# Attention masks as 1 + ln(count) in destination rows, and a table of turned counts

## The chip, the cores and the metric

The kernel runs on one core of a Trainium2 chip, in one launch. The metric is the device time of that core in microseconds, from the start of the program to its end. The core has five engines with instruction streams of their own (PE or TensorE, DVE or VectorE, ACT or ScalarE, POOL or GpSimd, SP or SyncE) and 16 DMA engines that move data between its SBUF and the device memory.

## The reference

A graph of 3125 nodes with 96 features and 103,125 edges (in the code NT = 25 tiles of 128 nodes, padded to NP = 3200) runs through four residual steps, each followed by a layer norm:

```python
# three layers of graph attention (4 heads of 24)
h = (x @ W).reshape(N, H, C)
e = leaky_relu(alpha_s[src] + alpha_d[dst], 0.2)
ex = exp(e - segment_max(e, dst)[dst])
out = segment_sum(h[src] * (ex / segment_sum(ex, dst)[dst])[:, :, None], dst) + b
x = relu(out)
...
pooled = segment_sum(feature[src], dst) + (1.0 + eps[0]) * feature     # neighbour sum, then two matmuls
...
scores = clip(einsum('ehd,ehd->eh', q, k), -10.0, 10.0)                # dot attention; rows = src, cols = dst
w = exp(scores) / segment_sum(exp(scores), rows)[rows]
res = segment_sum(w[:, :, None] * v, rows)
...
msg = relu(x[src] + edge_attr @ We + be)                               # edge messages, then two matmuls
```

## The kernel before

The edges are not walked one by one. `begin` scatters them into two dense tables of 3200 x 3200 u16 counts in device memory (`counts0`, `counts1`; together they say how many edges lead from a source, the row, to a destination, the column), while it also sorts the edges for the last step. From then on the attentions and the neighbour sum are dense work over tiles of 128, weighted with the counts. A block is BT = 5 destination tiles, BW = 640 nodes; there are NB = 5 blocks. The stages follow one another with all engines meeting between them.

`make_edge_rows` (the tables stage) takes 25 strips of 128 sources. DVE adds the two halves into f32 (L648), ACT's queue stores them as `totals`, PE turns the strip (625 transposes, L637), DVE takes min(count, 1) into bf16 (L660), and ACT's queue stores these as `edge_rows`, rows of destinations.

`gat_project` and `source_rows` project the nodes for an attention layer. DVE and POOL find a shift (`shift`, a reduction over all partitions, L571) which makes the source part positive; `src_row` then holds (1 - 0.2) times the shifted source part, alike in all partitions, for each head.

`gat_attend` is one layer. For a block of destinations, the maximum over the edges of each destination comes first: 40 maxima a block (5 tiles, 4 heads, 2 halves of the row, L903), each a product of `edge` (bf16) with `src_row` and a running maximum with an accumulator. For block 0 they run before everything (the opening of the layer); those of block j + 1 are spread over the units of block j (`max_at`, every 2.25 units). `columns` makes three numbers for each destination and head from them. Then 100 units a block follow: a unit is one source tile for one head. The units are grouped in runs (`RUN_TILES` = 9, 8, 8 source tiles, for each of 4 heads; 12 runs a block). While the units of one run are worked on, the logit rows of the next run are made, five pieces (one for each destination tile) of 1152 or 1024 sources: pieces 0 and 1 by DVE in one pass (L925, tensor_scalar add, max), pieces 2 to 4 by ACT in two (L986 relu, L994 add); in the last block DVE makes all five. A unit: PE turns its five 128 x 128 logit tiles into PSUM (L1064, two buffers), ACT takes the exp into `prob` (L1017), DVE multiplies with the counts of the tile (L970, `cnt`, 11 buffers loaded from `totals`), and PE adds up the values of two units at a time, four units later (LAG = 4, L1050, 8 matmuls a pair). At a block's end ACT copies the sums (L1005), PE turns them (L1033) and DVE divides (`output`, L937 to L943). POOL scatters sorted edges beside all this for about half of each layer.

`gin_pool` (the neighbour sum) multiplies x with the counts of `totals`, 500 matmuls (L1136), five loads of five tiles for each block, and one PSUM buffer, which DVE has to empty (L1149) between blocks.

`dot_attend` takes, for each block of rows and each source tile s, four heads of scores (L1415, L1418), the exp on ACT (L1460), the clip on DVE (L1474, 1280 elements, two heads at once), the product with counts on DVE (L1476) and the values on PE (L1436). The rows there are sources, and `totals` has them the wrong way round, so PE turns five 128 x 128 tiles of counts for each s (`turn_counts`, L1405) between scores 1 and 2 of the tile before, and ACT copies them to SBUF (L1454).

All waits are semaphores written out by hand; an engine works off its instructions strictly in the order of the program.

## Time and profile before

| | us |
|---|---|
| median of 3 runs (7421.5 to 7442.3) | 7439.0 |
| the profiled execution | 7440.9 |
| its span in the profile | 7439.1 |
| stage up to the tables (`begin`) | 0 to 1739 |
| tables | 1739 to 2013 |
| attention layer 0: opening, steady part | 2013 to 2106, 2106 to 2945 |
| layers 1 and 2: opening, steady part | 90, 837 and 91, 836 |
| projections between layers | 43 and 42 |
| neighbour sum | 4911 to 5063 |
| dot attention | 5255 to 5940 |
| edge messages | 5955 to 7370 |

The stages' borders are read from the first and last instructions of each; between them lie layer norms and the two-layer networks. An instruction's time is its own duration; start to start is less, since the next instruction of an engine begins while the last one ends. "Idle before" is the time in which the engine stood still in front of a group, and behind the arrow what it waited for.

### The profile page before, as it was taken

The numbers are of one execution on the slowest core, as the hardware profiler recorded it, in microseconds if no ns is written. First come the engines' busy times: TensorE is split into PE (matmuls) and PEld (weight loads), VectorE is DVE, ScalarE is ACT, GpSimd is POOL, SyncE is SP. The second block draws the span as 40 slices with busy tenths as digits, with TensorE's granted clock in tenths as the row PEclk, the third lists the DMA queues.
The fourth block names the chain that finished last, engine by engine and source line by source line (L and its number), as shares of the span: only waits on it lengthen the run. The fifth ranks groups of instructions, "written<-read, shape, count | busy, mean of one in ns | idle before, by whom it ended". The sixth has DMA issues, their size and how long they took to land. (4 is left out here: it accounts for less than half of the span.)

```text
span 7439.1 us, 67208 instructions
## 1 busy us (share of the span) xinstructions
PE 4058.4 (55%) x23558; PEld 2347.0 (32%) x23559; DVE 4450.0 (60%) x5590; ACT 2828.2 (38%) x3801; POOL 3486.2 (47%) x2716
## 2 busy tenths in 40 slices
PE   2111111112357779477794777886899835455444
PEld 1111111102334445244452444443333323233333
DVE  1434443234699997899997999934788812121113
ACT  1000000000068885488863888713766501111111
POOL 1887888882188600788006880000000055655562
PEclk6555555556689999799997999987889866666666
DMA  9122222227822221322212322251211121111111
GB/s 310 0 7 21 20 16 0 0 0 254 334 80 84 79 67 40 92 85 84 73 53 67 88 88 79 59 194 33 71 54 63 36 48 41 41 39 41 40 43 23
DMA packets 348629, 529.77 MB, mean 71 GB/s; under 512 B 172653, under 2 KB 202507, under 8 KB 341006
## 3 DMA queue, kind: packets, MB, share of 16 engines
q1 hardware_dynamic: 150686, 393.12, 16.4%
q0 software_dynamic: 174720, 69.73, 8.8%
q10 hardware_dynamic: 22896, 62.67, 2.1%
q8 instruction: 191, 3.13, 0.2%
q14 instruction: 136, 1.11, 0.1%
HBM read 390.42 MB, written 134.88 MB: 71 GB/s over the span
## 5 line engine op out<-in xcount | busy, mean ns | idle before, releaser
L316 POOL DMA_INDIRECT counts<-plcell_add,plcell_slot x806 | 1303.1, 1617 | 400.3 <-issue 237.3
L1558 POOL DMA_INDIRECT emxg<-xtab,emsrc x832 | 804.7, 967 | 560.2 <-DVE emsrc L1600 304.3
L986 ACT ACTIVATE ga0logit<-src_row,ga0cols 128x1024 f32<-128x1024 f32 (+1 forms) x144 | 170.0, 1182 | 2042.7 <-DVE ga0cols L917 2042.7
L399 DVE TENSOR_REDUCE plnlow<-plsame 128x13 f32<-128x1664 bf16 x62 | 117.0, 1888 | 1013.2 <-DMA counts<-plcell_add,plcell_slot 1013.2
L332 PE MATMUL plrows<-ident,plcell 128*128 128x128 f32 x806 | 185.8, 421 | 937.4 <-DVE plsame L391 936.5
L1549 POOL IOTA emlocal_id<- 128x128 f32 x1 | 0.2, 236 | 1478.6 <-issue 1478.6
L1643 PE MATMUL emps_m<-emwe,emfeatT 128*128 128x384 f32 x416 | 288.2, 789 | 690.2 <-issue 433.8
L1610 DVE TENSOR_TENSOR emsame<-emlocal_id,emrow 128x512 f32<-128x512 f32 x208 | 144.1, 693 | 698.1 <-DMA plbase_row<-slot_base 486.9
L1582 ACT ACTIVATE emfeatT<-emps_f 128x128 f32<-128x128 f32 x208 | 57.7, 277 | 1214.0 <-DMA ga2edge<-edge_rows 637.4
L332 PEld LDWEIGHTS plrows<-ident,plcell 128*128 128x128 f32 x806 | 161.5, 224 | 970.4 <-DVE plsame L391 969.4
L1017 ACT ACTIVATE ga0prob<-ga0psE,ga0src_fifth 128x640 f32<-128x640 f32 x500 | 386.7, 794 | 165.9 <-PE ga0psE L1064 153.1
L1017 ACT ACTIVATE ga1prob<-ga1psE,ga1src_fifth 128x640 f32<-128x640 f32 x500 | 386.7, 794 | 163.5 <-PE ga1psE L1064 150.1
L1017 ACT ACTIVATE ga2prob<-ga2psE,ga2src_fifth 128x640 f32<-128x640 f32 x500 | 386.7, 794 | 163.1 <-PE ga2psE L1064 151.1
L761 POOL DMA_INDIRECT sorted_edges<-ga1sstage,ga1sslot x273 | 398.1, 1458 | 82.8 <-issue 76.8
L761 POOL DMA_INDIRECT sorted_edges<-ga0sstage,ga0sslot x273 | 397.3, 1455 | 82.8 <-issue 76.8
L1064 PE MATMUL ga0psE<-ident,ga0logit 128*128 128x128 f32 x2500 | 349.1, 283 | 156.4 <-ACT ga0logit L994 107.4
L1064 PE MATMUL ga2psE<-ident,ga2logit 128*128 128x128 f32 x2500 | 348.7, 283 | 143.2 <-ACT ga2logit L994 93.8
L1064 PE MATMUL ga1psE<-ident,ga1logit 128*128 128x128 f32 x2500 | 346.9, 282 | 144.2 <-ACT ga1logit L994 94.7
L1460 ACT ACTIVATE dotwork<-dotpsS 128x640 f32<-128x640 f32 x500 | 350.5, 704 | 194.8 <-PE dotpsS L1418 189.0
L761 POOL DMA_INDIRECT sorted_edges<-ga2sstage,ga2sslot x260 | 381.7, 1468 | 78.8 <-issue 73.2
L970 DVE SCALAR_TENSOR_TENSOR ga0prob<-ga0prob,ga0cnt 128x640 f32<-128x640 f32 x500 | 396.0, 825 | 30.6 <-ACT ga0prob L1017 27.4
L970 DVE SCALAR_TENSOR_TENSOR ga2prob<-ga2prob,ga2cnt 128x640 f32<-128x640 f32 x500 | 396.7, 826 | 28.8 <-ACT ga2prob L1017 25.9
(348 smaller groups left out, 10123.3 us busy)
## 6 DMA issues: line engine op xcount, KB each, us to landing
counts<-plzeros SPq DMA_DIRECT2D x32, 1250.0 KB
erhalf<-counts SPq DMA_DIRECT2D x50, 800.0 KB, 10.0
totals<-ercnt ACTq DMA_DIRECT2D x25, 1600.0 KB
ga0cnt<-totals SPq DMA_DIRECT2D x125, 320.0 KB
ga1cnt<-totals SPq DMA_DIRECT2D x125, 320.0 KB
ga2cnt<-totals SPq DMA_DIRECT2D x125, 320.0 KB
gincnt<-totals SPq DMA_DIRECT2D x25, 1600.0 KB, 9.0
dotraw<-totals SPq DMA_DIRECT2D x25, 1600.0 KB, 6.7
```

The source lines that it names most:

```text
L316: nc.gpsimd.indirect_dma_start(counts[t % 2][:, :], bass.IndirectOffsetOnAxis(ap=cell_slot[:, g % 2, j:j + 1], axis=0), cell_add[:, g % 2, ...
L332: last = nc.tensor.transpose(rows[:, j * P:(j + 1) * P], cell[:, g * G + j:g * G + j + 1].to_broadcast([P, P]), ident[:])
L399: step(nc.vector.reduce_sum(nlow[:], same[:], axis=AX.X))
L761: nc.gpsimd.indirect_dma_start(edges["sorted"][:, :], bass.IndirectOffsetOnAxis(ap=slot[:, t:t + 1], axis=0), stage[:, k, t - i * G, :], N ...
L970: nc.vector.scalar_tensor_tensor(p, p, BIG, cnt[:, i % C_BUFS_GAT, :], ALU.min, ALU.mult).then_inc(prob_ready, 1)
L986: nc.scalar.activation(logit[:, r % 2, q, 0:width], src_row[:, h, first:first + width], ACT.Relu, bias=cols[:, j % 2, 2, q, h:h + 1]).then ...
L1017: nc.scalar.activation(prob[:, u % P_BUFS, :], psE[:, u % 2, 0:BW], ACT.Exp, bias=src_fifth[:, tile(r, t), h:h + 1]).then_inc(exp_ready, 1)
L1064: last = nc.tensor.transpose(psE[:, u % 2, q * P:(q + 1) * P], logit[:, r % 2, q, t * P:(t + 1) * P], ident[:])
L1460: nc.scalar.activation(work[:, s % W_BUFS, h, :].rearrange("p (f c) -> p f c", f=2), psS[:, h % 2, :, 0:HW], ACT.Exp).then_inc(exp_ready, 1)
L1558: nc.gpsimd.indirect_dma_start(xg[:, h, t, :], None, xtab[:, :], bass.IndirectOffsetOnAxis(ap=src[:, h, t:t + 1], axis=0)).then_inc(gather ...
L1610: nc.vector.tensor_tensor(same[:, v % 2, :, :], local_id[:].unsqueeze(1).to_broadcast([P, CT, P]), row[:, g % ROWS, lo:lo + CT, ED:ED + 1] ...
L1643: nc.tensor.matmul(ps_m[:, v % 2, 0:CT * D], featT[:, v % 2, :], we[:].rearrange("p t d -> p (t d)"), start=True, stop=True).then_inc(pre_ ...
```

## The change

Two tables replace `totals` and `edge_rows`, both f32 in rows of destinations: `turned_counts`, and `log_counts` with 1 + ln(count), or a very large negative number where there is no edge. The attention layers take them in the place of the 0/1 rows and of the products: `near` (for the maxima, now an add and a maximum, 1600 wide, f32) and `mask` (for the logits). A logit piece is now made in two steps, on all five pieces of a run: a bias pass (mask + destination bias, by ACT; in the last block pieces 2, 3 and 4 by DVE) and a finishing pass on DVE, (src_row max least) + piece. The products with counts are gone, and values wait for the exp alone. Buffers: 5 of `prob` (7), LAG 3 (4), 6 of `mask` (in place of 11 `cnt`). The shift, its reduction on POOL and two of six column steps are dropped. In `make_tables` ACT evaluates Ln from PSUM and copies the turned counts, DVE adds the halves and cleans up the logs, and all loads and stores are issued by SP. The neighbour sum loads the two u16 halves and adds them on DVE, in a ring of three pieces with two PSUM buffers. The dot attention loads `turned_counts` directly; its transposes, copies and PSUM step are gone, and SP waits for DVE's products before it reloads a buffer.

```diff
-        cnt = sb("cnt", [P, RING, NP])
-        half = sb("half", [P, RING, 2, NP], u16)
-        sign = sb("sign", [P, NT, BW], bf16)
+        half = sb("half", [P, RING, 2, BT, BW], u16)
+        cnt = sb("cnt", [P, OUTS, BT, BW])
+        flipped = sb("flipped", [P, OUTS, BT, BW])
+        logs = sb("logs", [P, OUTS, BT, BW])
...
+                    sp.wait_ge(copied, BT * (n + 1))
+                    sp.dma_start(to(turned_counts), flipped[:, n % OUTS]).then_inc(flipped_stored[n % OUTS], 16)
+                    sp.wait_ge(logs_made, n + 1)
+                    sp.dma_start(to(log_counts), logs[:, n % OUTS]).then_inc(logs_stored[n % OUTS], 16)
...
+                        nc.scalar.activation(logs[:, n % OUTS, q, :], ps[:, u % 3, 0:BW], ACT.Ln, bias=tiny[:, 0:1], scale=math.e).then_inc(log_made, 1)
+                        nc.scalar.activation(flipped[:, n % OUTS, q, :], ps[:, u % 3, 0:BW], ACT.Copy).then_inc(copied, 1)
...
+                    nc.vector.scalar_tensor_tensor(logs[:, n % OUTS], logs[:, n % OUTS], FAR, logs[:, n % OUTS], ALU.mult, ALU.min).then_inc(logs_made, 1)
...
-            nc.gpsimd.partition_all_reduce(shift[:], neg[:], P, bass.bass_isa.ReduceOp.max).then_inc(shifted, 1)
...
-        dve_tiles = lambda r: (0, 1, 2, 3, 4) if r >= (NB - 1) * RUNS else (0, 1)
+        BIAS_AT = (0, 1, 3, 4, 5)
+        MASK_AT = (1, 2, 4, 5, 6)
+        dve_tiles = lambda r: (2, 3, 4) if r >= (NB - 1) * RUNS else ()
...
-                    nc.vector.tensor_tensor_reduce(out=unused[:, 0:width], in0=edge[:, f, 0:width], in1=src_row[:, h, half], scale=1.0, scalar=0.0,
-                                                   op0=ALU.mult, op1=ALU.max, accum_out=top[:, q, h, f:f + 1]).then_inc(max_done, 1)
+                    nc.vector.tensor_tensor_reduce(out=unused[:], in0=near[:, f, :], in1=src_row[:, h, f * HALF:(f + 1) * HALF], scale=1.0, scalar=LOWEST,
+                                                   op0=ALU.add, op1=ALU.max, accum_out=top[:, q, h, f:f + 1]).then_inc(max_done, 1)
...
+                    nc.vector.scalar_tensor_tensor(part, src_row[:, h, first:first + width], least[:, j * BT + q, h:h + 1], part, ALU.max, ALU.add).then_inc(logit_ready, 1)
...
-                    dve.wait_ge(exp_ready, u + 1)
-                    p = prob[:, u % P_BUFS, :]
-                    nc.vector.scalar_tensor_tensor(p, p, BIG, cnt[:, i % C_BUFS_GAT, :], ALU.min, ALU.mult).then_inc(prob_ready, 1)
+                        for q in range(BT):
+                            if t == BIAS_AT[q] and q in dve_tiles(r + 1):
+                                add_bias(r + 1, q)
+                            if t == MASK_AT[q]:
+                                finish_logit(r + 1, q)
...
+                    nc.scalar.activation(logit[:, r % 2, q, 0:width], mask[:, k, 0:width], ACT.Identity, bias=dst_bias[:, j % 2, q, h:h + 1]).then_inc(act_biased, 1)
...
-                        for q in range(BT):
-                            last = nc.tensor.transpose(flatC[:, q * P:(q + 1) * P], raw[:, n % RING, q, (s % BT) * P:(s % BT + 1) * P], ident[:])
-                        last.then_inc(c_turned, 1)
...
-                                nc.scalar.activation(cnt[:, t % C_BUFS, :], flatC[:, 0:BW], ACT.Copy).then_inc(c_kept, 1)
```

Three places show how the instructions stand. VectorE in the second attention layer (ga1), while the units of an early run of a block are worked on; before:

```order
L903 ISA ga1unused,ga1top<-ga1edge,src_row 128x1600
L903 ISA ga1top 128x1
L970 SCALAR_TENSOR_TENSOR ga1prob<-ga1prob,ga1cnt 128x640 x2
L903 ISA ga1unused,ga1top<-ga1edge,src_row 128x1600
L903 ISA ga1top 128x1
L925 TENSOR_SCALAR ga1logit<-src_row,ga1cols 128x1152
L970 SCALAR_TENSOR_TENSOR ga1prob<-ga1prob,ga1cnt 128x640 x2
L903 ISA ga1unused,ga1top<-ga1edge,src_row 128x1600
L903 ISA ga1top 128x1
L925 TENSOR_SCALAR ga1logit<-src_row,ga1cols 128x1152
L970 SCALAR_TENSOR_TENSOR ga1prob<-ga1prob,ga1cnt 128x640 x2
```

and now (`ISA` rows are a maximum and the reading of its accumulator):

```order
L902 ISA ga1unused,ga1top<-ga1near,src_row 128x1600
L902 ISA ga1top 128x1
L934 SCALAR_TENSOR_TENSOR ga1logit<-src_row,ga1least,ga1logit 128x1152
L902 ISA ga1unused,ga1top<-ga1near,src_row 128x1600
L902 ISA ga1top 128x1
L934 SCALAR_TENSOR_TENSOR ga1logit<-src_row,ga1least,ga1logit 128x1152
L902 ISA ga1unused,ga1top<-ga1near,src_row 128x1600
L902 ISA ga1top 128x1
L934 SCALAR_TENSOR_TENSOR ga1logit<-src_row,ga1least,ga1logit 128x1152 x2
L902 ISA ga1unused,ga1top<-ga1near,src_row 128x1600
L902 ISA ga1top 128x1
```

The products have gone from between the maxima, and five finishing passes stand in the order M F M F M F F M F.

ScalarE in the same layer; before:

```order
L1017 ACTIVATE ga1prob<-ga1psE,ga1src_fifth 128x640 x4
L986 ACTIVATE ga1logit<-src_row,ga1cols 128x1024
L1017 ACTIVATE ga1prob<-ga1psE,ga1src_fifth 128x640
L986 ACTIVATE ga1logit<-src_row,ga1cols 128x1024
L1017 ACTIVATE ga1prob<-ga1psE,ga1src_fifth 128x640
L994 ACTIVATE ga1logit<-ga1logit,ga1cols 128x1024
L1017 ACTIVATE ga1prob<-ga1psE,ga1src_fifth 128x640
L986 ACTIVATE ga1logit<-src_row,ga1cols 128x1024
```

and now:

```order
L992 ACTIVATE ga1logit<-ga1mask,ga1dst_bias 128x1024
L1008 ACTIVATE ga1prob<-ga1psE,ga1src_fifth 128x640
L992 ACTIVATE ga1logit<-ga1mask,ga1dst_bias 128x1024
L1008 ACTIVATE ga1prob<-ga1psE,ga1src_fifth 128x640 x2
L992 ACTIVATE ga1logit<-ga1mask,ga1dst_bias 128x1024
L1008 ACTIVATE ga1prob<-ga1psE,ga1src_fifth 128x640
L992 ACTIVATE ga1logit<-ga1mask,ga1dst_bias 128x1024
L1008 ACTIVATE ga1prob<-ga1psE,ga1src_fifth 128x640
L992 ACTIVATE ga1logit<-ga1mask,ga1dst_bias 128x1024
```

One bias pass follows each of the first two exps, then those of units 3, 4 and 5; the second pass of a piece is no longer here.

TensorE in the dot attention, one source tile; before:

```order
L1405 MATMUL dotpsC<-ident,dotraw 128x128 x5
L1415 MATMUL dotpsS<-dotq_four,dotk_four 128x320 x2
L1418 MATMUL dotpsS<-dotq_two,dotk_two 128x320 x2
L1415 MATMUL dotpsS<-dotq_four,dotk_four 128x320 x2
L1418 MATMUL dotpsS<-dotq_two,dotk_two 128x320 x2
L1436 MATMUL dotpsO<-dotwork,hx 32x320 x8
L1415 MATMUL dotpsS<-dotq_four,dotk_four 128x320 x2
L1418 MATMUL dotpsS<-dotq_two,dotk_two 128x320 x2
```

and now:

```order
L1403 MATMUL dotpsS<-dotq_four,dotk_four 128x320 x2
L1406 MATMUL dotpsS<-dotq_two,dotk_two 128x320 x2
L1403 MATMUL dotpsS<-dotq_four,dotk_four 128x320 x2
L1406 MATMUL dotpsS<-dotq_two,dotk_two 128x320 x2
L1403 MATMUL dotpsS<-dotq_four,dotk_four 128x320 x2
L1406 MATMUL dotpsS<-dotq_two,dotk_two 128x320 x2
L1403 MATMUL dotpsS<-dotq_four,dotk_four 128x320 x2
L1406 MATMUL dotpsS<-dotq_two,dotk_two 128x320 x2
L1421 MATMUL dotpsO<-dotwork,hx 32x320 x8
```

Nothing stands between scores 1 and 2 any more, and the values follow the fourth score as before.

## Rows read from the trace of the kernel before

**Rows 1.** Stages: us, then busy us and instructions by engine, PE clock, DMA share, GB/s.

```profile
1739.00:2013.00 274.00, 118.81 (x625) 107.30 (x625) 179.27 (x150) 0.00 (x0) 0.00 (x0) 0.67 0.94 373
2013.00:2106.00 93.00, 1.19 (x6) 1.22 (x7) 78.33 (x93) 6.98 (x6) 74.47 (x57) 0.50 0.39 120
2106.00:2945.00 839.00, 663.07 (x4546) 376.25 (x4544) 791.06 (x1041) 666.82 (x792) 390.43 (x304) 0.97 0.25 73
...
5255.00:5940.00 685.00, 646.16 (x4650) 251.15 (x4650) 580.96 (x536) 431.48 (x632) 0.00 (x0) 0.92 0.18 61
```

**Rows 2.** Groups in the first layer's steady part: busy us, mean ns, idle before.

```profile
L970 DVE SCALAR_TENSOR_TENSOR ga0prob<-ga0prob,ga0cnt 128x640 f32<-128x640 f32 x500 | 396.0, 825 | 30.6 <-ACT ga0prob L1017 27.4 <-issue 2.9
L1017 ACT ACTIVATE ga0prob<-ga0psE,ga0src_fifth 128x640 f32<-128x640 f32 x500 | 386.7, 794 | 165.9 <-PE ga0psE L1064 153.1 <-issue 12.6
...
L903 DVE CUSTOM_DVE_ANT_0 ga0unused<-ga0edge,src_row 128x1600 bf16<-128x1600 bf16 (+1 forms) x159 | 287.1, 1805 | 16.3 <-DMA ga0edge<-edge_rows 16.2
...
L994 ACT ACTIVATE ga0logit<-ga0logit,ga0cols 128x1024 f32<-128x1024 f32 (+1 forms) x141 | 167.8, 1190 | 0.0
...
L925 DVE TENSOR_SCALAR ga0logit<-src_row,ga0cols 128x1024 f32<-128x1024 f32 (+1 forms) x154 | 129.4, 840 | 0.0
```

**Rows 3.** Instructions in time, first layer: start us, us, what, idle before.

```profile
2401.71 1.14 ACT L986 ACTIVATE ga0logit<-src_row,ga0cols 128x1024 f32<-128x1024 f32 x1
...
2402.75 0.79 ACT L1017 ACTIVATE ga0prob<-ga0psE,ga0src_fifth 128x640 f32<-128x640 f32 x1
...
2407.36 1.81 DVE L903 CUSTOM_DVE_ANT_0 ga0unused<-ga0edge,src_row 128x1600 bf16<-128x1600 bf16 x1
...
2409.11 0.80 DVE L925 TENSOR_SCALAR ga0logit<-src_row,ga0cols 128x1024 f32<-128x1024 f32 x1
...
2410.76 1.48 ACT L1017 ACTIVATE ga0prob<-ga0psE,ga0src_fifth 128x640 f32<-128x640 f32 x2 [0.35 <-PE ga0psE L1064]
```

**Rows 4.** The copies that end blocks 0, 3 and 4, on ACT.

```profile
2278.01 1.30 ACT L1005 ACTIVATE ga0o_sb<-ga0psO 128x640 f32<-128x640 f32 x2
...
2807.88 1.30 ACT L1005 ACTIVATE ga0o_sb<-ga0psO 128x640 f32<-128x640 f32 x2 [0.28 <-PE ga0psO L1050]
...
2938.76 1.30 ACT L1005 ACTIVATE ga0o_sb<-ga0psO 128x640 f32<-128x640 f32 x2 [2.43 <-PE ga0psO L1050]
```

**Rows 5.** Transfers from 2001 to 2014, then 4911 to 5063: GB/s by slice; packets, MB, share.

```profile
GB/s 0 0 0 0 0 51 358 358 362 366 358 354 362 374 358 354 358 370 370 354 362 370 358 358 358 370 362 362 362 366 366 358 366 358 366 362 351 370 370 358
...
q10 hardware_dynamic: 3141, 4.02, 88.6%
...
GB/s 117 411 396 395 395 397 395 395 396 395 396 240 347 257 278 383 280 251 338 193 274 375 270 272 350 323 131 377 255 266 369 290 278 297 2 0 0 0 0 0
...
q1 hardware_dynamic: 16512, 40.96, 75.4%
```

**Rows 6.** Dot attention: PE, then DVE in time; the group of L1405.

```profile
5376.20 0.77 PE L1405 MATMUL dotpsC<-ident,dotraw 128*128 128x128 f32 x5
...
5381.01 0.77 PE L1405 MATMUL dotpsC<-ident,dotraw 128*128 128x128 f32 x5
5381.61 0.43 PE L1415 MATMUL dotpsS<-dotq_four,dotk_four 128*128 128x320 bf16 x2
...
5386.74 0.83 DVE L1474 TENSOR_SCALAR dotwork<-dotwork 128x1280 f32<-128x1280 f32 x1 [0.20 <-ACT dotwork L1460]
...
5389.01 0.82 DVE L1474 TENSOR_SCALAR dotwork<-dotwork 128x1280 f32<-128x1280 f32 x1
...
L1405 PE MATMUL dotpsC<-ident,dotraw 128*128 128x128 f32 x625 | 104.1, 301 | 29.8 <-DMA dotraw<-totals 21.0 <-DVEq L1489 8.9
```

**Rows 7.** Whole span, by line: neighbour sum's products, and the add of halves.

```profile
L1136 PE MATMUL ginps<-gincnt,x 128*96 128x320 f32 x500 | 138.0, 438 | 13.6 <-DMA gincnt<-totals 8.9 <-DVE xT L1149 4.7
...
L648 DVE TENSOR_TENSOR ercnt<-erhalf 128x3200 f32<-128x3200 uint16 x25 | 87.1, 3483 | 59.7 <-DMA erhalf<-counts 59.7
```

**Rows 8.** Between layers, POOL.

```profile
2960.50 0.38 POOL L571 PARTITION_ALL_REDUCE shift<-gp1neg  x1 [392.83 <-DVEq L495]
```

More of the change, by code:

```diff
@@ new lines, in _ @@
+                for n, (j, k) in enumerate(pieces):
+                    if n >= RING:
+                        sp.wait_ge(summed, n - RING + 1)
+                    for w, part in enumerate(halves_rows):
+                        sp.dma_start(half[:, n % RING, w], part[k * BW:(k + 1) * BW, j * BW:(j + 1) * BW].rearrange("(t p) c -> p t c", p=P)).then_inc(loaded[n % RING], 16)
+                    if n >= 2:
+                        store(n - 2)
+                for n in (len(pieces) - 2, len(pieces) - 1):
+                    store(n)
@@ L820, in gat_attend @@
         logit = sb("logit", [P, 2, BT, RW_MAX])
+        mask = sb("mask", [P, M_BUFS, RW_MAX])
         prob = sb("prob", [P, P_BUFS, BW])
-        cnt = sb("cnt", [P, C_BUFS_GAT, BW])
-        edge = sb("edge", [P, 2, HALF], bf16)
+        near = sb("near", [P, 2, HALF])
         unused = sb("unused", [P, HALF], bf16)
@@ new lines, in add_bias, with finish_logit @@
+                def add_bias(r, q):
+                    j, c, h = runs[r]
+                    width = RUN_TILES[c] * P
+                    k, uses = mask_slot(r, q)
+                    if r >= 2:
+                        dve.wait_ge(turned, run_end(r - 2))
+                    dve.wait_ge(mask_loaded[k], 16 * (uses + 1))
+                    nc.vector.tensor_scalar(logit[:, r % 2, q, 0:width], mask[:, k, 0:width], dst_bias[:, j % 2, q, h:h + 1], None, ALU.add).then_inc(dve_biased, 1)
+                def finish_logit(r, q):
@@ L948, in _ @@
                 columns(0)
-                for q in dve_tiles(0):
-                    make_logit(0, q)
+                for q in range(BT):
+                    finish_logit(0, q)
                 dve.wait_ge(bias_loaded, 16)
@@ L1108, in gin_pool @@
         sem = lambda n: nc.alloc_semaphore("gin" + n)
-        cnt = sb("cnt", [P, NT, BW])
+        RING = 3
+        half = sb("half", [P, RING, 2, BT, BW], u16)
+        cnt = sb("cnt", [P, RING, BT, BW])
         eps = sb("eps", [D, 1])
         ps = ctx.enter_context(nc.psum_tensor("ginps", [D, 2, 2, 512], f32))
-        cnt_loaded = [sem(f"cnt_loaded{k}") for k in range(BT)]
-        eps_loaded, eps_made, used, kept = (sem(n) for n in ("eps_loaded", "eps_made", "used", "kept"))
+        loaded = [sem(f"loaded{k}") for k in range(RING)]
+        eps_loaded, eps_made, summed, used, kept = (sem(n) for n in ("eps_loaded", "eps_made", "summed", "used", "kept"))
+        pieces = [(j, k) for j in range(NB) for k in range(NB)]
         with nc.Block() as block:
@@ L1126, in _ @@
             @block.tensor
             def _(pe):
-                pe.sem_inc(used, BT)
-                with pe.Fori(0, NB) as j:
-                    pe.wait_ge(kept, j + 1)
-                    for s in range(NT):
-                        if s % BT == 0:
-                            pe.wait_ge(cnt_loaded[s // BT], 16 * j + 16)
+                for n, (j, k) in enumerate(pieces):
+                    if k == 0 and j >= 2:
+                        pe.wait_ge(kept, j - 1)
+                    pe.wait_ge(summed, n + 1)
+                    for t in range(BT):
+                        s = k * BT + t
@@ L1145, in _ @@
                 dve.wait_ge(eps_made, 1)
-                with dve.Fori(0, NB) as j:
-                    dve.wait_ge(used, j * BT + 2 * BT)
-                    block_T = xT[:, bass.ds(j * BW, BW)].rearrange("p (f c) -> p f c", f=2)
-                    nc.vector.scalar_tensor_tensor(block_T, block_T, eps[:, 0:1], ps[:, 0, :, 0:HW], ALU.mult, ALU.add).then_inc(kept, 1)
+                for n, (j, k) in enumerate(pieces):
+                    add_parts(n)
+                    if k == 2 and j:
+                        keep(j - 1)
+                keep(NB - 1)
 def mlp_norm(nc, a, layer, ident, xT, y):
```

368 lines of the change are left out of this document (161 added, 207 removed).

## The prediction

> **What bounds the kernel now.** I first cut the span into stages with the view of busy time by stretch [rows 1]; the reader is to see that no engine is full over the whole program, but that each stage has a bound of its own. The tables stage (1739 to 2013 us) keeps DVE only 179 of 274 us busy and the 16 DMA engines at 0.94: transfers bound it. An attention layer is an opening (93 us, VectorE alone, 40 maxima) and a steady part (839 us, three times). There DVE is busy 791 us, ACT 667, PE 663. The neighbour sum is PE's: 138.0 us busy, 13.6 idle [rows 7]. In the dot attention PE is busy 646 of 685 us.
>
> The groups of instructions of one steady part [rows 2] say what DVE does: 500 products with counts (L970, 396 us), 159 maxima (L903, 287), 154 logit pieces (L925, 129). ACT does 500 exps (387) and two passes for each logit piece it owns (141 each of L986 and L994). The marks between blocks [rows 4] split it: three blocks take 529.9 us, 176.6 each, and the last, without maxima, 130.9.
>
> **Part 1, tables.** Removed: 40.96 MB of u16 halves read in rows of 6400 bytes, 40.96 MB of totals written, 20.5 MB of bf16 edge rows. Added: the same halves in rows of 1280 bytes (32,000 descriptors) and two f32 tables, 81.9 MB in rows of 2560 bytes (32,000). Writes in rows of 1280 bytes take 0.886 x 16 x 13 us / 3141 = 58.7 ns of an engine each, reads of 2560 bytes 0.754 x 16 x 152 / 16,512 = 111 ns [rows 5]. So (32,000 x 58.7 + 32,000 x 111) / 16 = 339 us. By the best slices of the same rows (360 and 395 GB/s) it is 40.96/360 + 81.9/395 = 321 us. I take 330, and keep 16 us in which the DMA engines idled before (6% of 274): 346, so **+72 us**. Reads may differ from writes of that size, and the single queue could leave gaps: +45 to +125. The engines don't bound it: a piece needs two DVE passes of 3200 elements (3.48 us each by L648 [rows 7]) and ten ACT passes of 640, which at the 0.79 us of an exp are 7.9, against 13 us of transfers a piece. Two output buffers give 26 us for 7.9 of ACT, 3.5 of DVE and two stores of some 4 us each, so they are free in time.
>
> The Trainium skill ("DMA: Bandwidth & Descriptors", Specifications) gives about 358 GB/s between HBM and one core; by it the 122.9 MB would take 343 us. The slices of 395 GB/s [rows 5] stand above that figure, so I use the rows.
>
> **Part 2, opening of a layer (three times).** The maxima read f32 rows, twice the bytes, all 1600 wide (80 of 200 were 1525). One load is 819 KB: 2.1 us at 395 GB/s, against four maxima, over 7 us, so it stays hidden; the first load of a layer is late by 1 us and 16 of the maxima grow by 0.05 us. Six masks (3.4 MB) in the queue may delay one load by 1 us. Then five bias passes feed five finishing passes: about the length of the six ACT passes now. **+3 us each, +10.**
>
> **Part 3, steady part.** Gone: 500 L970 and 154 L925 on DVE, one of two ACT passes. New on DVE: 300 finishing passes (max, then add) over two f32 tensors of 1024 or 1152 elements. L970 has the same form at 640: 0.826 us; L648 at 3200 takes 3.483, so 1.038 ns an element: 1.22 and 1.36 us, and 0.07 less from start to start (L903 of 1.81 us is followed 1.75 us later [rows 3]): 1.15 and 1.29. On ACT one bias pass for each of 264 pieces: 1.15 us, 1.04 from start to start; an exp takes 0.79, two take 1.48, so 0.70 from start to start [rows 3].
> By sums alone a block with maxima needs DVE 72 + 40 x 1.75 + 6 = 148 us, ACT 100 x 0.70 + 60 x 1.08 = 135, PE about 132 (663/5). That would be 28 us less than now. But the new order ties them in a ring. The first finishing pass of the next run waits for ACT's first bias pass, which stands in ACT's order behind the first exp of this run; that exp waits for PE's transposes, and these for the last finishing pass of this run. Let that pass end at 0. The exp starts at 0.85 (L925 starts at 2409.11 and takes 0.80; the exp starts at 2410.76 [rows 3]), the bias pass is done at 2.75. Then come five finishing passes and the maxima that stand between them: three of 1.75 us in most runs. So a run takes 2.75 + 5 x 1.15 + 3 x 1.75 = 13.8 us (14.7 with 1152 elements); one maximum fits into the 2.75. Only in a run with two or fewer inside does it fall to 12.3 to 12.8. Walking the 12 runs of a block by the maxima's places (every 2.25 units) I get 3 x 14.7 + 3 x 13.9 + 2 x 12.7 + 12.9 + 12.3 + 12.8 + 13.3 = 162, and 1 for the columns. The output of the block before, which DVE does behind the third finishing pass while PE waits for it, adds 5 (the last one runs from 2940 to 2945 [rows 1, 4]).
> In the last block DVE also makes three of five bias passes itself, in its own order just ahead of the pass that needs them: from the second ACT bias (done at 4.5) 1.15 + 3 x (0.82 + 0.05 + 1.15) = 11.8 us a run, 12.9 with 1152: 3 x 12.9 + 9 x 11.8 + 5 = 150, where now 130.9 stand.
> A layer is then 163 + 3 x 168 + 150 = 817 us. The same kind of hand sum for a block now (74 + 18 + 69 + 1 + 5, and 5.4 of DMA wait, a third of L903's 16.2 [rows 2]) gives 172 where 176.6 are measured, 3% short. Part of what it misses is coupling that the ring has already, so I add 12 us: 829, against 833 (2106 to 2938.76 [rows 1, 4]). **-3 a layer, -9**; between -40 and +30 a layer. The products' 396 us of DVE are thus almost all given back, to the finishing passes and the ring's idle time. The 5.4 us waits disappear, since the near loads are no longer behind count loads of the last units.
>
> Part 3 rests on a full rate for a pass over two f32 tensors. L970 shows it: 640 elements in 0.826 us [rows 2].
> The Trainium skill ("Vector Engine (DVE) Microarchitecture Reference", Points that are easy to get wrong) says of scalar_tensor_tensor that two sources in SBUF that aren't bf16 halve the throughput, with none of the read ports left for the accumulator. L970 has no accumulator and speaks against it; the maxima do keep one, and no row has them with two f32 sources (rival C).
>
> **Part 4, between layers.** The minimum's negation, POOL's reduction (0.38 us) and the hand-over fall away [rows 8]: -1 us each for two layers, **-2**; in the first they lie beside the zero filling.
>
> **Part 5, neighbour sum.** Pieces now come as two u16 halves (32,000 descriptors of 1280 bytes, 117 us at 58.7 ns over 16 engines: under PE's 138) and one DVE add of 3.48 us, under PE's 5.5 us a piece. The first add is bare, +3.5; the second PSUM buffer saves the 4.7 us in which PE waited for DVE [rows 7]: **-1**, between -5 and +15.
>
> **Part 6, dot attention.** PE loses 625 transposes, ACT 125 copies. PE works without a gap: 4.82 us a source tile (from L1405 to L1405), of which the transposes of counts are 0.60 (from L1405 to the next score). DVE needs 2.27 us for a pair of heads where nothing holds it [rows 6], 4.54 a tile. So DVE is next: 0.28 saved of 0.60, less some coupling, 0.25 x 125 = 31. At each of five block starts 1.3 us of transposes stand bare, 6.5. The first count load (the wait of 21.0 us has 7 of them inside the stage) is then beside PE's first scores, 4.5. **-42**, between -25 and -50.
>
> **Sum.** 72 + 10 - 9 - 2 - 1 - 42 = +28. The profiled execution took 7440.9 us with its span of 7439.1, the median of the three timed runs is 7439.0: **7469 us**. A measurement can tell about 0.3%, 22 us, from no change.
>
> **Rivals.** A, faster: the ring is not closed as I walk it, and DVE runs at its sum. A block is 148 + 3%, 152, four times, and the last 131 by PE: 739 a layer, -94; three layers -282 in place of -9: 7196. With half of it 7335. For it: DVE now runs at 95% of its time. Against: now its logit pieces need nothing from ACT. It decides where PE's wait for finishing passes is under 0.5 us a run. Chance 0.18 for half or more.
> B, slower: the tables stage pays for its one queue. SP waits for the STT of a piece before it issues that piece's store of logs, and the next loads stand behind this. If the share of the DMA engines drops from 0.94 to 0.75, the stage is 330/0.75 = 440 us, +166 in place of +72: 7563. It decides where the queue holds less work than the 3.5 us of that STT. For it: loads and stores had a queue each. Against: a piece brings 12 us of work into the queue. Chance 0.14.
> C, far slower: a maximum over two f32 sources takes two cycles an element, 1.66 us more, 600 times: 8465. L970's full rate is the nearest row and says no. Chance 0.04. By the sentence of the Trainium skill told in part 3 (the same page and section) it is what would happen.
> D, no gain in dot attention: DVE's 2.27 us a pair are seen where no score follows; beside scores its pairs may never close up, and removing transposes only lengthens PE's wait. Then the sum lacks 42: 7511. For it: PE must also wait for the exps of its two score buffers. Chance 0.07.
> The forecast has the rest, 0.57.
>
> **Chances and range.** The forecast's own spread (tables 20 us, layers 50, dot 10) is some 55 about 7469: 0.2 of it falls under 7417 and 0.27 within 22 us of 7439. With A faster and B, C and D slower: faster 0.18 + 0.57 x 0.2 = 0.29; same 0.57 x 0.27 = 0.15, and 0.08 more where a weak A meets a weak B: 0.23; slower 0.48. The range 7320 to 7575 takes in B, D and the nearest tenth of A, and leaves out most of A and C, 0.2 together.
>
> **What would show it.** Right: the tables stage near 346 us with DMA over 0.9; DVE idle before finishing passes, waiting for ACT's bias, about 1 us a run; the last block of a layer near 150 us; dot attention near 643 with DVE over 93% busy. Wrong: a maximum of another length than 1.82 us, a layer's steady part under 800, or waits of ACT for mask loads.

## The result and the profile after

| | before | after |
|---|---|---|
| time, median | 7440.63 us (7421.53 to 7458.27) | 7531.15 us (7503.43 to 7541.72) |
| ratio | 1 | 1.0114, 95% interval 1.0097 to 1.0132 |
| span of the profiled execution | 7439.1 us | 7505.6 us |

The changed kernel is slower, by 90 us in the medians and 66 in the profiled executions. The forecast was 7469.

The view of busy time by stretch of the changed kernel, with the columns of [rows 1]: tables, opening of the first layer, its steady part, dot attention.

```profile
1748.00:2067.00 319.00, 143.98 (x625) 116.64 (x625) 172.59 (x52) 163.84 (x251) 0.00 (x0) 0.56 1.01 386
2067.00:2160.00 93.00, 1.01 (x5) 1.01 (x6) 83.39 (x93) 7.12 (x6) 76.29 (x58) 0.50 0.51 167
2160.00:3022.00 862.00, 707.73 (x4547) 391.35 (x4545) 709.74 (x711) 646.21 (x769) 387.36 (x303) 0.93 0.29 89
5376.00:6021.00 645.00, 583.80 (x4025) 172.14 (x4025) 575.84 (x542) 362.93 (x516) 0.00 (x0) 0.91 0.19 64
```

Against [rows 1]: the tables stage runs from 1748.5 to 2066.9, 318.4 us (+42; from first instruction to first instruction it was 1739.3 to 2015.6), with its DMA share at 1.01. The steady part has lost 81 us of DVE's work (791 to 710) and yet is 23 us longer. The dot attention, with what stands just ahead of it, is 49 us shorter. From the last copy of one layer to that of the next it was 970.1 and 969.3 us (2939.4, 3909.5, 4878.8); now the view of one line's instructions has this (median ns, first and last start):

```profile
L998 ACT ACTIVATE ga0o_sb<-ga0psO x10: 697/706/715, 2340.0 to 3017.0; 128x640 f32<-128x640 f32 x10
L998 ACT ACTIVATE ga1o_sb<-ga1psO x10: 698/703/712, 3333.6 to 4012.4; 128x640 f32<-128x640 f32 x10
L998 ACT ACTIVATE ga2o_sb<-ga2psO x10: 698/703/712, 4333.7 to 5012.6; 128x640 f32<-128x640 f32 x10
```

995.4 and 1000.2 us, so +25 and +31 a layer. The rest of the 66 us lies in stages that the change doesn't touch: the scatters ahead of the tables took 9 more, the edge messages 13 less. Two of the experiments below (the table in bf16, the transposes put back) leave the layers' code as it is; their four layer times are 994.8 to 1000.1 us. So a difference of 5 us in one layer can be chance.

The copies that end blocks 0, 3 and 4 answer [rows 4]:

```profile
2340.04 1.29 ACT L998 ACTIVATE ga0o_sb<-ga0psO 128x640 f32<-128x640 f32 x2
...
2872.76 1.30 ACT L998 ACTIVATE ga0o_sb<-ga0psO 128x640 f32<-128x640 f32 x2
...
3016.39 1.30 ACT L998 ACTIVATE ga0o_sb<-ga0psO 128x640 f32<-128x640 f32 x2 [1.49 <-PE ga0psO L1041]
```

Three blocks with maxima take 532.7 us, 177.6 each (176.6 before, 168 forecast), the last one 143.6 (130.9 before, 150 forecast), the first 179.6 from 2160.4 (163 forecast). The forecasts of the blocks are without the 12 us a layer that were added for coupling.

The groups of the same steady part, with the columns of [rows 2]:

```profile
L1008 ACT ACTIVATE ga0prob<-ga0psE,ga0src_fifth 128x640 f32<-128x640 f32 x500 | 386.0, 793 | 212.1 <-PE ga0psE L1054 188.7 <-issue 17.4 <-PE ga0psO L1041 3.0
...
L902 DVE CUSTOM_DVE_ANT_0 ga0unused<-ga0near,src_row 128x1600 bf16<-128x1600 f32 x160 | 295.4, 1846 | 0.3
L1054 PEld LDWEIGHTS ga0psE<-ident,ga0logit 128*128 128x128 f32 x2495 | 283.7, 148 | 312.4 <-DVE ga0logit L934 131.8 <-issue 99.6 <-ACT ga0prob L1008 79.7
L934 DVE SCALAR_TENSOR_TENSOR ga0logit<-src_row,ga0least,ga0logit 128x1024 f32<-128x1024 f32 x200 | 255.2, 1289 | 80.8 <-ACT ga0logit L992 73.2 <-issue 6.5
L992 ACT ACTIVATE ga0logit<-ga0mask,ga0dst_bias 128x1024 f32<-128x1024 f32 x176 | 200.9, 1141 | 0.0
L934 DVE SCALAR_TENSOR_TENSOR ga0logit<-src_row,ga0least,ga0logit 128x1152 f32<-128x1152 f32 x95 | 134.6, 1424 | 54.7 <-ACT ga0logit L992 49.0 <-issue 5.0
```

The maxima over f32 rows cost nearly what the bf16 ones did (1.85 us in the mean, 1.81 before, when a part of them was only 1525 wide), and their DMA waits are gone. But here are three waits that belong together: DVE's finishing passes (L934) wait 122 us for ACT's bias passes (L992), TensorE's transposes (L1054, in the row of their weight loads, PEld) 132 us for the finishing passes, and ACT's exps (L1008), behind which the bias passes stand, 189 us for the transposes. DVE's 122 us are 93 waits, in 60 runs, so bias passes behind the first of a run hold it up as well. That is the ring, as instructions in time (DVE's maxima and three of the five finishing passes left out):

```profile
2576.05 1.31 PE L1054 MATMUL ga0psE<-ident,ga0logit 128*128 128x128 f32 x10 [1.23 <-DVE ga0logit L934]
2576.86 0.79 ACT L1008 ACTIVATE ga0prob<-ga0psE,ga0src_fifth 128x640 f32<-128x640 f32 x1 [2.40 <-PE ga0psE L1054]
...
2577.55 1.14 ACT L992 ACTIVATE ga0logit<-ga0mask,ga0dst_bias 128x1024 f32<-128x1024 f32 x1
...
2578.72 1.28 DVE L934 SCALAR_TENSOR_TENSOR ga0logit<-src_row,ga0least,ga0logit 128x1024 f32<-128x1024 f32 x1 [0.93 <-ACT ga0logit L992]
...
2588.81 1.27 DVE L934 SCALAR_TENSOR_TENSOR ga0logit<-src_row,ga0least,ga0logit 128x1024 f32<-128x1024 f32 x1
...
2590.14 1.33 PE L1054 MATMUL ga0psE<-ident,ga0logit 128*128 128x128 f32 x5 [3.72 <-DVE ga0logit L934]
...
2591.50 0.79 ACT L1008 ACTIVATE ga0prob<-ga0psE,ga0src_fifth 128x640 f32<-128x640 f32 x1 [3.67 <-PE ga0psE L1054]
```

From the first exp of one run to that of the next it is 14.64 us, where the prediction had 13.8. Look at the last transposes too: after 3.72 us without work TensorE takes 1.33 us for five, where ten after a shorter gap, at 2576.05, took 1.31. The view by stretch has the granted clock (the third number from the end): 1.00, full speed, for the ten and for the units before the gap, and 0.50 from the five transposes on:

```profile
2576.05:2577.30 1.25, 1.25 (x11) 1.08 (x11) 1.25 (x1) 0.44 (x1) 0.95 (x2) 1.00 0.66 205
2578.50:2586.40 7.90, 7.90 (x52) 4.26 (x50) 7.68 (x8) 7.80 (x11) 6.38 (x6) 1.00 0.07 18
2590.14:2593.00 2.86, 2.86 (x12) 1.48 (x13) 1.74 (x2) 1.50 (x2) 2.26 (x2) 0.50 0.75 272
```

### The profile page after: what moved, and what is told of

It is laid out like the page before. It is cut to its first block and busy times, and to the rows that moved or that the text cites. A ratio compares the mean times of both kernels' runs of the same rounds, so it can differ in the third digit from the quotient of the medians.

```text
span 7505.6 us, 64611 instructions
## 1 busy us (share of the span) xinstructions
PE 4163.3 (55%) x22933; PEld 2332.4 (31%) x22934; DVE 4280.9 (57%) x4520; ACT 2844.5 (38%) x3853; POOL 3477.9 (46%) x2713
## 5 line engine op out<-in xcount | busy, mean ns | idle before, releaser
L1054 PE MATMUL ga0psE<-ident,ga0logit 128*128 128x128 f32 x2500 | 380.2, 294 | 241.0 <-DVE ga0logit L934 218.8
L1054 PE MATMUL ga2psE<-ident,ga2logit 128*128 128x128 f32 x2500 | 380.5, 294 | 228.9 <-DVE ga2logit L934 204.4
L1054 PE MATMUL ga1psE<-ident,ga1logit 128*128 128x128 f32 x2500 | 382.4, 295 | 224.9 <-DVE ga1logit L934 201.2
L934 DVE SCALAR_TENSOR_TENSOR ga2logit<-src_row,ga2least,ga2logit 128x1024 f32<-128x1024 f32 (+1 forms) x300 | 396.9, 1335 | 139.8 <-ACT ga2logit L992 126.2
L934 DVE SCALAR_TENSOR_TENSOR ga1logit<-src_row,ga1least,ga1logit 128x1024 f32<-128x1024 f32 (+1 forms) x300 | 398.1, 1339 | 137.6 <-ACT ga1logit L992 116.3
L934 DVE SCALAR_TENSOR_TENSOR ga0logit<-src_row,ga0least,ga0logit 128x1024 f32<-128x1024 f32 (+1 forms) x300 | 396.6, 1334 | 136.9 <-ACT ga0logit L992 123.7
L1008 ACT ACTIVATE ga2prob<-ga2psE,ga2src_fifth 128x640 f32<-128x640 f32 x500 | 385.7, 793 | 215.5 <-PE ga2psE L1054 201.6
L1008 ACT ACTIVATE ga1prob<-ga1psE,ga1src_fifth 128x640 f32<-128x640 f32 x500 | 385.9, 793 | 213.9 <-PE ga1psE L1054 198.5
L1008 ACT ACTIVATE ga0prob<-ga0psE,ga0src_fifth 128x640 f32<-128x640 f32 x500 | 386.0, 793 | 212.1 <-PE ga0psE L1054 188.7
L752 POOL DMA_INDIRECT sorted_edges<-ga0sstage,ga0sslot x273 | 388.8, 1424 | 82.7 <-issue 76.8
```

The source lines that it names most:

```text
L752: nc.gpsimd.indirect_dma_start(edges["sorted"][:, :], bass.IndirectOffsetOnAxis(ap=slot[:, t:t + 1], axis=0), stage[:, k, t - i * G, :], N ...
L934: nc.vector.scalar_tensor_tensor(part, src_row[:, h, first:first + width], least[:, j * BT + q, h:h + 1], part, ALU.max, ALU.add).then_inc ...
L1008: nc.scalar.activation(prob[:, u % P_BUFS, :], psE[:, u % 2, 0:BW], ACT.Exp, bias=src_fifth[:, tile(r, t), h:h + 1]).then_inc(exp_ready, 1)
L1054: last = nc.tensor.transpose(psE[:, u % 2, q * P:(q + 1) * P], logit[:, r % 2, q, t * P:(t + 1) * P], ident[:])
```

## The experiments

All but the last three start from the changed kernel and are meant to change one thing of it, and all are given as medians, with the ratio to the kernel before (the changed kernel has 1.0114). The kernel before was timed again beside each group of them; its medians were 7436.9 to 7441.7 us.

**Is it the ring?** In the first, DVE adds the bias of a run's first piece itself, so its first finishing pass waits for no ACT pass: more work for DVE, a link of the ring less. The passes are also issued a unit earlier.

```diff
-        BIAS_AT = (0, 1, 3, 4, 5)
-        MASK_AT = (1, 2, 4, 5, 6)
+        BIAS_AT = (0, 0, 1, 3, 4)
+        MASK_AT = (0, 1, 2, 4, 5)
...
-        dve_tiles = lambda r: (2, 3, 4) if r >= (NB - 1) * RUNS else ()
+        dve_tiles = lambda r: (0, 3, 4) if r >= (NB - 1) * RUNS else (0,)
...
+                for q in dve_tiles(0):
+                    add_bias(0, q)
```

> The changed kernel, but in every run VectorE makes the bias pass of logit piece 0 itself (in the last block pieces 0, 3 and 4), right behind the run before, and ScalarE's bias passes stand one place earlier. Ring theory: VectorE no longer waits 2.75 us at each run for the first exp and the first bias pass behind it, a run of 8 with three maxima falls from 14.4 to some 12.7 us (0.87 + 5 x 1.20 + 3.3 x 1.75), a layer by 60 us, the whole by 180: about 7350 us, 0.988 of the kernel before. Rival, work theory (the layers are longer because a finishing pass takes 1.34 us on average and the engines simply have this much to do): VectorE gets 0.8 us more in each run, 0 to +40 us a layer; no gain. Rival, loads of masks or rows set the pace: no difference beyond 10 us.

Measured: 7341.88 us, 0.9867 (0.984 to 0.9893), 189 us less. The layers take 941.4 and 942.1 us. In the second, DVE gets the same work at the other end of the run, where it takes no link out of the ring (`dve_tiles` is `(4,)` in place of `()`; the passes are issued as in the changed kernel).

> The changed kernel, but VectorE makes the bias pass of piece 4 in all blocks, just ahead of its finishing pass: the same work moved from ScalarE to VectorE as for piece 0, and the first piece still waits for ScalarE. Ring theory: the pass lies inside the ring, a run grows by 0.8 us, 48 runs a layer by 40 us, the whole by about 115: 7650 us. Theory that ScalarE's 60 bias passes a block are what is too much: a gain of 1 us a run, 150 us in all, as for piece 0.

Measured: 7634.73 us, 1.027 (1.024 to 1.03). The same instructions in both, in other places: 293 us between them. So it isn't DVE's sum that bounds the steady part. Of the first one's gain these two can't say how much is the link and how much the earlier places.

The third leaves all work where it is and only issues ACT's bias passes and the finishing passes up to a unit earlier.

```diff
-        BIAS_AT = (0, 1, 3, 4, 5)
-        MASK_AT = (1, 2, 4, 5, 6)
+        BIAS_AT = (0, 1, 2, 3, 4)
+        MASK_AT = (1, 2, 3, 4, 5)
```

> The changed kernel with only the places of the passes moved: bias passes after units 0 to 4, finishing passes at 1 to 5 (they were at 0, 1, 3, 4, 5 and 1, 2, 4, 5, 6), so fewer maxima stand between the first and the last finishing pass of a run, and more behind the last, where VectorE waits anyway. Ring theory: one maximum of 1.75 us leaves the ring in most runs, and the gap takes 1 us of it free: 0.7 to 1 us less for some 35 of 48 runs a layer, 25 to 35 us a layer, 75 to 105 in all: about 7440 us. Work theory: nothing changes, within 20 us.

Measured: 7384.92 us, 0.9927 (0.99 to 0.9954): 146 us for two rows of numbers. The layers take 952.5 and 951.4 us, 43 and 49 less, where 25 to 35 were expected: the ring's direction is borne out, its size not. Two things can make the difference, and no run parts them. DVE's wait for bias passes in 2160 to 2950 fell from 109 to 67 us; the walk had only the first bias pass of a run on the path, and the later ones may be on it too. And TensorE's granted clock in the steady part is 0.97 in place of 0.93, which by the experiment on the clock below is worth some 9 to 14 us a layer. All of this gain comes from the order of issue, but a part of it may come by way of the clock. In the first experiment the clock is hardly a part: from 2200 to 2880 it was 0.93 there, against 0.92 in the changed kernel.

**What made a run 0.8 us longer than forecast?** First the finishing pass. Its threshold is a pointer to a column of `least`, which L970's product had not. Here it is a constant. So the values are those of another threshold; the instructions are the same in number and size.

```diff
-                    nc.vector.scalar_tensor_tensor(part, src_row[:, h, first:first + width], least[:, j * BT + q, h:h + 1], part, ALU.max, ALU.add).then_inc(logit_ready, 1)
+                    nc.vector.scalar_tensor_tensor(part, src_row[:, h, first:first + width], -1.0, part, ALU.max, ALU.add).then_inc(logit_ready, 1)
```

> The changed kernel, with the threshold of the finishing pass (max, then add) given as a constant, -1, in place of the pointer to a column of per-row values; what is computed is another threshold, so the outputs differ. Ring theory: a finishing pass is some 0.06 us shorter from start to start (1.15 in place of 1.20 us), five of them lie in each run's ring, 60 runs, three layers: 0.06 x 5 x 60 x 3 = 54 us, so 7475 to 7490 us, and the passes at 1.22 to 1.23 us for 1024 elements. Rival: the pass is longer than 640 elements would have it because its three operands are all f32 in SBUF, and the pointer costs nothing: 1.29 us again, 7525 to 7540 us.

Measured: 7442.49 us, 0.9999 (0.9983 to 1.0015), 89 us less. The group:

```profile
L934 DVE SCALAR_TENSOR_TENSOR ga0logit<-src_row,ga0logit 128x1024 f32<-128x1024 f32 x200 | 245.1, 1236 | 84.2 <-ACT ga0logit L992 77.1 <-issue 5.8
```

1236 ns in place of 1289. The layers are 970.9 and 976.0 us, 24 less each: the 5 x 0.053 x 60 = 16 us of the passes, and half as much again, which I put down to what waits for them. Between the profiled spans it is 70 us, and three times 24 are 72; the 89 of the medians has some chance in it.

Then the clock. Sixteen transposes of the identity stand ahead of TensorE's wait for the finishing passes of a run, in the gap (they write the PSUM buffer that the next unit overwrites, so they wait for the exp that reads it). The first run of a layer has none.

```diff
-                        if t == 0:
-                            pe.wait_ge(logit_ready, BT * (r + 1))
                         if u >= 2:
                             pe.wait_ge(exp_ready, u - 1)
+                        if t == 0:
+                            for n in range(16 if u >= 2 else 0):
+                                nc.tensor.transpose(psE[:, u % 2, 0:P], ident[:], ident[:])
+                            pe.wait_ge(logit_ready, BT * (r + 1))
```

> The changed kernel, with 16 extra transposes of the identity on TensorE (into the PSUM buffer that the next unit overwrites) just ahead of its wait for the finishing passes of the next run, some 2.3 us of work with no use, in an idle gap of 2 to 4 us. Clock theory: after that gap the first five transposes of a run take 1.33 us in place of 0.66, within the ring; with TensorE busy in the gap its granted clock stays at 1 and each run is 0.5 us shorter: 0.5 x 60 x 3 = 90 us at most, 7440 to 7490 us, granted clock of the steady part at 0.97 or more. Rival: the gap is too short or the extra work overruns it: the granted clock stays near 0.93 and the time is 7530 us or, where the extra transposes stand in front of real work, up to 7600.

Measured: 7475.53 us, 1.0049 (1.0034 to 1.0065), 56 us less, with 944 useless instructions a layer. The steady part by stretch, with a run's first transposes, and these as instructions in time:

```profile
2155.00:3007.00 852.00, 774.93 (x5492) 477.21 (x5490) 708.96 (x710) 645.16 (x769) 389.84 (x303) 0.98 0.29 90
...
2579.98:2580.70 0.72, 0.72 (x7) 0.55 (x8) 0.72 (x1) 0.00 (x0) 0.72 (x1) 1.00 0.64 160
```

```profile
2577.04 1.97 PE L1053 MATMUL ga0psE<-ident 128*128 128x128 f32 x16 [0.78 <-ACT ga0prob L1008]
...
2579.98 0.77 PE L1056 MATMUL ga0psE<-ident,ga0logit 128*128 128x128 f32 x5 [0.97 <-DVE ga0logit L934]
...
2580.67 1.27 PE L1041 MATMUL ga0psO<-ga0prob,hx 128*32 128x320 f32 x8
2580.78 0.80 ACT L1008 ACTIVATE ga0prob<-ga0psE,ga0src_fifth 128x640 f32<-128x640 f32 x1 [3.11 <-PE ga0psE L1056]
```

The granted clock is 0.98 in place of 0.93, the five transposes 0.77 us in place of 1.33, and the exp starts 0.80 us after their start in place of 1.36. The layers are 986.6 and 986.1 us, 9 and 14 less, outside the 994.8 to 1000.2 of the kernels with the layers unchanged. So the clock is part of it, but the gain is only some 0.2 us a run of the 0.56. In the changed kernel TensorE waited for finishing passes 53 times, 113 us in all, so many gaps are shorter than the 3.72 us of this one; in a gap shorter than their 2 us the useless transposes stand in front of real work, so the clock itself may cost more than they give back. The medians fell by more than these layers explain: of the 46 us between the two profiled spans, 5 lie ahead of the tables and 9 behind the dot attention's scores, in code that is the same.

**Is the tables stage bound by bytes?** The turned counts are small whole numbers, so bf16 holds them: the table, `flipped` and the dot attention's `cnt` in bf16, 20.5 MB less to write, with as many instructions on every engine.

> The changed kernel, but the table of turned counts is bf16 (the counts are small whole numbers), stored and loaded so. Theory that transfers bound the tables stage (122.9 MB in 319 us, 386 GB/s): 20.5 MB less to write, 53 us less, and dot attention as before: about 7480 us. Rival, the stage stands on its chain of two output buffers (ScalarE waits 132 us for stores) and the queue's order rather than on bytes: under 15 us less.

Measured: 7475.22 us, 1.0054 (1.0036 to 1.0071). The stage:

```profile
1735.00:2018.00 283.00, 134.15 (x625) 110.37 (x625) 172.49 (x51) 163.61 (x251) 0.00 (x0) 0.65 0.99 362
```

282.5 us in place of 318.4, DMA share 0.99, DVE and ACT as busy as before: the transfers bound it, and the one queue left no gap. At the 386 GB/s of before the saved bytes would have given the 53 us that I expected. It is 36, since the rate fell to 362 GB/s (16,000 of the rows written are now 1280 bytes in place of 2560; that shorter rows are the reason is likely, but not shown). The medians fell by 56; between the profiled spans it is 45, of which 13 lie ahead of the tables in code that is the same.

**Is the gain in the dot attention TensorE's?** The transposes of counts and ACT's copy of them are put back, on the turned counts and with no use for their result; the product still reads the loaded table.

```diff
+                        for q in range(BT):
+                            last = nc.tensor.transpose(flatC[:, q * P:(q + 1) * P], cnt[:, n % RING, q, (s % BT) * P:(s % BT + 1) * P], ident[:])
+                        last.then_inc(c_turned, 1)
...
+                                nc.scalar.activation(spare[:, t % 2, :], flatC[:, 0:BW], ACT.Copy).then_inc(c_kept, 1)
```

> The changed kernel, with the dot attention given back what it lost: for each source tile five transposes of counts on TensorE (of the turned counts, their result is used by nothing) and a copy out of PSUM on ScalarE. The product with counts still reads the loaded table. Theory: the 49 us that this stage gained are TensorE's transposes, TensorE being the engine without a gap; expected +40 to +60, 7575 to 7590 us, TensorE about 645 us busy in the stage. Rival: the gain came from VectorE no longer waiting for ScalarE's copy of counts (here it waits for none); then nearly nothing comes back, 7530 to 7545 us.

Measured: 7558.7 us, 1.0162 (1.013 to 1.0194): 28 us by the medians, 36 by the ratios (each uncertain by some 25). In the trace the scores run from 5395.0 to 6058.0, 663 us, against 621 in the changed kernel (5383.6 to 6005.0) and 664 in the one before (5263.3 to 5927.3). So the transposes on TensorE together with the copies on ACT are the stage's whole gain; no run puts back one of the two alone. The rival, that DVE no longer waits for ACT's copy, is refuted: here DVE's products wait for no copy, and the gain is gone all the same. That the total rose less than the stage lies within its interval.

**Together, and the ring cut for nothing.** First piece on DVE and table in bf16:

> The two edits that gained alone, together: in every run VectorE makes the first piece of a run by itself (bias pass and finishing pass, no wait for ScalarE), and the table of turned counts is kept in bf16. They lie in different stages, so if the ring of engines is a matter of the attention layers and the tables stage one of transfers, their gains add: 7531 - 95 (measured for the first) - 56 (measured for the second, its ratio to the kernel before 1.0054 against 1.0114 less 11 us of noise either way) gives 7280 to 7300 us, ratio 0.980 to 0.983. If both had acted through one cause (fewer bytes in flight, or chip noise), it would stay near 7340.

Measured: 7287.78 us, 0.9789 (0.9767 to 0.981). The two gains add: 7531 less 189 less 56 would be 7286. DVE is now 642 of 680 us busy (2200 to 2880), so its extra bias passes may have a price. The next gives them back to ACT, at a place where ACT waits anyway: the first bias pass of run r + 2 at the last unit of run r, ahead of the exp that closes the ring. The other passes are issued earlier too, and the maxima are spread over two units less, so this is not one change alone.

```diff
-        BIAS_AT = (0, 1, 3, 4, 5)
-        MASK_AT = (1, 2, 4, 5, 6)
+        BIAS_AT = (-1, 0, 1, 2, 3)
+        MASK_AT = (0, 1, 2, 3, 4)
...
-        COLUMNS_AT = UNITS - RUN_TILES[-1] - 2
+        COLUMNS_AT = UNITS - RUN_TILES[-1] - 4
...
+                add_bias(1, 0)
...
+                    if r + 2 < len(runs) and t == RUN_TILES[c] - 1:
+                        add_bias(r + 2, 0)
```

> The ring is cut on ScalarE, without work for VectorE: the bias pass of the first piece of run r+2 is issued at the last unit of run r, ahead of the first exp of run r+1, where ScalarE otherwise waits for TensorE; the other pieces follow at units 0 to 3, and the finishing passes at units 0 to 4. The table of turned counts is in bf16 as before. Ring theory: VectorE's first finishing pass has its bias ready long before, so VectorE runs without waits at its own sum: 60 passes (20 of 1.35 and 40 of 1.20 us from start to start, 75), 40 maxima of 1.77 (71) and the output (6), 152 us a block in place of 177.6; the first four blocks of a layer gain 25 each less coupling, 80 to 100 a layer against the changed kernel, 25 to 45 against the kernel that gave VectorE the first piece (940 us a layer). 7288 (that kernel with the bf16 table) - 3 x 35 = 7180 us, ratio 0.960 to 0.975. Rival: with the ring cut TensorE is next at once (transposes and products together 663 to 700 us a layer, each coupled with the exps), and it stays at 7280 or is slower, because five bias passes early in a run delay the exps that TensorE waits for.

Measured: 7264.99 us, 0.9762 (0.9738 to 0.9786): 23 us better than the kernel ahead of it, not the 108 expected. The two intervals overlap, but the layers take 926.6 and 928.3 us where that kernel had 938.0 and 935.8. Last, the finishing passes a unit later, `(1, 2, 3, 4, 5)`.

> The same kernel with the finishing passes one unit later, at units 1 to 5. If VectorE is the bound after the cut, their place in the run matters little, since the maxima fill the rest in any order: within 15 us of the kernel before it in this list. If the time in which TensorE waits for the last finishing pass still counts, it is 30 us or more slower.

Measured: 7238.91 us, 0.9738 (0.9717 to 0.976), 26 us better where I expected within 15 of it or worse. The intervals overlap here too, and the layers, 925.0 and 918.0 us, are 2 and 10 less, so this gain is hardly clear of chance. Its waits, 2200 to 2880 (us in total, times, longest):

```profile
PEld ga0psE L1057 <- ACT ga0prob L1009: 135.6, 214, 2.6
ACT ga0prob L1009 <- PE ga0psE L1057: 114.2, 122, 7.0
...
DVE ga0logit L934 <- ACT ga0logit L992: 48.6, 27, 5.8
...
PEld ga0psE L1057 <- DVE ga0logit L934: 25.9, 18, 4.1
```

TensorE waits 26 us for finishing passes (112 in the changed kernel, same stretch), and 136 for exps (53). That fits the rival that I had written beside the experiment before: with the ring cut, TensorE and ACT are next, which pass two score buffers back and forth. That it is bias passes early in a run which delay the exps is my reading; no run moves them alone. This version is 2.6% faster than the kernel before and 3.9% faster than the changed one.

## Why the prediction came out as it did

The sign held, and so did the ring. The sum lacked 62 us by the medians, 38 by the profiled spans. That it came so near is in part luck: the steady parts missed by 86 us, and the tables (30) and the dot attention (7) made up for a part of it in the other direction.

- **Part 3, steady part, -3 a layer: this step failed, on the size of its terms.** Measured +23, +26 and +28 from the first exp of a layer's steady part to its last copy, +77 where the sum had -9. The ring is there as I walked it, with its three waits, and it loosened or tightened as the first three experiments had it. But it is slower than the walk: DVE waits 2.0 us a run for bias passes (122 us in 60 runs), where I had given about 1 as the sign. I took the finishing pass as L970's form at another length, 1.15 us from start to start, and it is 1.20 with the pointer; the constant threshold gives back 24 us a layer, most of the 29 that were missed. I had also left TensorE at its full clock, while its new gaps cost 0.56 us where they are long, 9 to 14 us a layer as far as the useless transposes give it back. No run has both, so whether the two add up is not known. And the 12 us that I added for coupling are not told apart by any run. A run of the walk with three maxima had 13.8 us; four in a row, by their first exps from 2562.51 to 2620.07, have 14.35, 14.64, 13.93 and 14.64. (For 1152 elements the terms as written give 14.5, and not 14.7; that is 1 us a block.)
- **The last block**, forecast 150 us: 143.6, so 13 us are lost as against the block before the change, not 19. Why it is less is not taken apart.
- **Part 1, tables, +72: +42**, just under my range of 45 to 125. The sum by descriptors, 58.7 and 111 ns, gives 84.9 ns a mean one; it was 1.007 x 16 x 319 / 65,600 = 78 ns. The 16 us of idle that I had kept were not there at all. The best slices, 321 us, were the right bound: 122.9 MB at 386 GB/s. The Trainium skill ("DMA: Bandwidth & Descriptors", Specifications) gives about 358 GB/s between HBM and one core, as half of a stack's 716. The trace, with one core at work, does not agree: 386 over the whole stage and 397 to 413 in most slices.
- **Part 6, dot attention, -42: -49**, of which 42 between the first and the last score and 7 ahead of the first, where a load was waited for. Right in size, and the transposes and copies put back show whose it is. The sign that I gave for DVE as the next bound, over 93% busy, is not quite met: 548 of the 600 us from 5400 to 6000, 91%.
- **Parts 2, 4 and 5**: an opening is 93.5 us against 90.5, the 3 forecast. From a layer's last copy to the next layer's first instruction it is 44.6 and 47.8 us (48.5 and 48.0 before; forecast -1 each). The stretch between the layers' end and the dot attention fell by 5, forecast 1. None of these is more than a few us.
- **Rival A** (ring not closed) did not happen in this kernel: TensorE waits 113 us for finishing passes in 60 runs, 1.9 us a run, where A needed under 0.5. A part of it was to be had: the two rows of numbers give 7385, where half of A was 7335. **Rival B** (one queue) is refuted by a DMA share of 1.01. **Rival C** (half rate for two f32 sources) is refuted: the median maximum of the first layer takes 1819 ns, and took 1812 before. The Trainium skill ("Vector Engine (DVE) Microarchitecture Reference", Points that are easy to get wrong) has half the throughput for scalar_tensor_tensor on two sources in SBUF that aren't bf16. The trace does not agree: the finishing pass is that form, and with a constant it took 1236 ns for 1024 elements, where the prediction's rows (0.826 us for 640, 1.038 ns an element more) give 1225. **Rival D** is refuted by the 42 us that the scores gained.

## What to carry to other kernels

When an edit moves work from the engine that bounds a stage, ask next in which order the others hand on to each other: here 81 us of DVE's work went and the stage grew, since ACT's bias pass stood behind an exp that waited for TensorE, TensorE for DVE, and DVE for the bias pass. Walk one period of that ring with durations of the very form, operands included, since each 0.05 us in it counted five times a run in sixty runs a layer, and try the order of issue before anything else: two rows of numbers gave 146 us, more than the whole change had cost (90). And where a stage's DMA share is near 1, count transfers before instructions: a narrower table was worth 36 us.

## What was not expected of the hardware

- A pass with two tensors and a scalar by pointer is some 50 ns longer than with a constant (1289 against 1236 ns for 1024 elements, 1424 against 1377 for 1152).
- After 3.72 us without work TensorE ran five transposes in 1.33 us at a granted clock of 0.50, its lower level (1.2 GHz); with useless work in the gap they took 0.77 at 1.00, and the granted clock of the stage rose from 0.93 to 0.98. The kernel gained 56 us by the medians, 46 by the profiled spans, 33 of them in the three layers, with 2832 instructions that compute nothing.
- Reads in rows of 1280 and writes of 2560 bytes, mixed, ran at 386 GB/s over 319 us.
